# Hot tables and weights laid out by partition, fewer one-off transfers, and a different place for two batches of one-hots in a DLRM interaction tower

### What is the reference?

```python
B, F, D = 2048, 26, 128
e  = stack([tbl_f[ids[:, f]] for f in range(26)], axis=1)        # tables of 1000 to 125000 rows
sd = einsum('bfd,bd->bf', e, dense)
ss = einsum('bfd,bgd->bfg', e, e)
z  = concatenate([dense, sd, ss[:, iu, ju]], axis=1)             # 128 + 26 + 325 columns
h  = concatenate([z, dense], axis=1)                             # 607
h  = maximum(h @ W_top1 + b_top1, 0)                             # 607 x 512
h  = maximum(h @ W_top2 + b_top2, 0)                             # 512 x 256
y  = h @ W_top3                                                  # 256 x 1
```

### Which lines change?

Tables of the hot fields, W_top2, the pair rows of W_top1 and the small vectors are given to the kernel laid out as they stand in SBUF, by partition, so that a partition reads one long run; the zeroing of w1z and its many loads by line become one load. The order of the loads changes: the hot ids of the first pair come in two pieces, six tiles of the dense features come early and the rest last, tables are staged in other buffers (w1z, w2, dots and the late part of dense). ScalarE rounds six tables at once before the first hot batch, and the last one after that batch. In the first pair, VectorE makes the first one-hot batch of the second pair between the Gram copies of tile 0 and tile 1, and the second batch after those of tile 1.

```diff
--- before.py
+++ after.py
@@ (in build)
...
+    N1 = io["W_top1"].shape[1]
...
+    N2 = io["W2"].shape[1] * P // N1
...
+    EARLY = 6
...
+    chunks_of = {f: io[f"tbl_{f - 1}"].shape[1] // D for f in hot}
...
@@ -130,23 +137,20 @@
         rows = [sb(f"rows{u}", [P, len(cold) * D]) for u in range(2)]
         dense = sb("dense", [P, TILES * P])
         ident = sb("ident", [P, P])
-        stage = sb("stage", [P, CHMAX * D])
         parts = [sb(f"table_part{i}", [K, TABLE], fp32r) for i in range(2)]
         row_of = sb("row_of", [P, CHMAX], i32)
         row_of32 = sb("row_of32", [P, CHMAX])
-        hot_ids = sb("hot_ids", [K, ids_at[-1]], i32)
+        hot_ids = sb("hot_ids", [P, ids_at[-1]], i32)
         onehot = [sb(f"onehot{v}", [K, max(chunks[i] * wide[i] for i in range(v, NH, 2))], fp32r) for v in range(2)]
         feats = [sb(f"feats{u}", [P, P * PAD]) for u in range(2)]
 
         dots = sb("dots", [P, (NF - 1) * P])
         z = [sb(f"z{u}", [P, ZC * P]) for u in range(2)]
-        w1ab = sb("w1ab", [P, 2 * N1])
         w1d = sb("w1d", [P, N1])
         w1z = sb("w1z", [P, ZC * N1])
         w2 = sb("w2", [P, C1 * N2])
-        w3 = sb("w3", [P, C2])
-        b1 = sb("b1", [P, C1])
-        b2 = sb("b2", [P, C2])
+        vectors = sb("vectors", [P, C2 + C1 + C2])
+        w3, b1, b2 = vectors[:, 0:C2], vectors[:, C2:C2 + C1], vectors[:, C2 + C1:]
         h1 = sb("h1", [P, C1 * P])
         h2 = sb("h2", [P, C2 * P])
         h2w = sb("h2w", [P, P])
@@ -170,9 +174,9 @@
         ident_ready = sem("ident_ready")
         setup_done = sem("setup_done")
         w1d_ready = sem("w1d_ready")
-        w1z_zeroed = sem("w1z_zeroed")
         idx_staged = sem("idx_staged")
         dense_placed = sem("dense_placed")
+        first_hot_ids_loaded = sem("first_hot_ids_loaded")
         hot_ids_loaded = sem("hot_ids_loaded")
         tiles_begun = sem("tiles_begun")
         gathered = [[sem(f"gathered{u}_{i}") for i in range(NC)] for u in range(2)]
@@ -198,24 +202,16 @@
         stored = sem("stored")
 
         w1 = io["W_top1"]
+
+
         weight_loads = [
-            (w2[:, :].rearrange("p (c n) -> p c n", c=C1), io["W_top2"].rearrange("(c p) n -> p c n", p=P)),
-            (w3[:, :], io["W_top3"].rearrange("(c p) o -> p (c o)", p=P)),
-            (b1[:, :], io["b_top1"].rearrange("(c p) -> p c", p=P)),
-            (b2[:, :], io["b_top2"].rearrange("(c p) -> p c", p=P)),
+            (0, vectors[:, :], io["vectors"][:, :]),
+            (0, w1d[:, :], w1[0:D, :]),
+            (0, h1[:, :], w1[D + PAIRS:, :]),
+            (3, w1z[:, :], io["W1_pairs"][:, :]),
+            (4, w2[:, :], io["W2"][:, :]),
+            (HOT, dense[:, EARLY * P:], io["dense_by_tile"][:, EARLY * P:]),
         ]
-
-
-        for f0, width, g0, n, c, row in pieces:
-            for f in range(f0, f0 + width):
-                g = max(g0, f + 1)
-                if g < g0 + n:
-                    first = D + f * (NF - 1) - f * (f - 1) // 2 + g - f - 1
-                    at = row + (g - g0) * width + f - f0
-                    weight_loads.append((w1z[at:row + n * width:width, c * N1:(c + 1) * N1],
-                                         w1[first:first + g0 + n - g, :]))
-
-        weight_loads += [(w1ab[:, 0:N1], w1[0:D, :]), (w1ab[:, N1:], w1[D + PAIRS:, :])]
 
         block = ctx.enter_context(nc.Block())
 
@@ -237,14 +233,15 @@
 
 
 
-        staged = [rows[1][0:K, s * CHMAX * D:s * CHMAX * D + chunks_of[hot[s]] * D] for s in range(2)]
-        room = [(w1ab, 2 * N1), (dots, (NF - 1) * P), (stage, CHMAX * D)]
-        for f in hot[2:]:
+        staged, at = [], 0
+        for s, f in enumerate(hot):
             n = chunks_of[f] * D
-            home = next(i for i, (_, left) in enumerate(room) if left >= n)
-            tensor, left = room[home]
-            staged.append(tensor[0:K, left - n:left])
-            room[home] = tensor, left - n
+            if s in (2, 4, 7):
+                at = 0
+            home = (rows[1], rows[1], w1z, w2, dots, dots, dots, dense[:, EARLY * P:])[s]
+            at = 0 if s == 3 else at
+            staged.append(home[0:K, at:at + n])
+            at += n
 
         def last_h1p(c):
 
@@ -253,9 +250,9 @@
         def last_h2p(c):
             return (h2p, h1p)[c][:, 0:P]
 
-        def load_hot_ids(eng, k):
-            eng.dma_start(hot_ids[:, :], io["hot_ids"][bass.ds(k, 1), :].partition_broadcast(K)) \
-               .then_inc(hot_ids_loaded, 16)
+        def load_hot_ids(eng, k, first, last, loaded):
+            eng.dma_start(hot_ids[:, first:last], io["hot_ids"][bass.ds(k, 1), first:last].partition_broadcast(P)) \
+               .then_inc(loaded, 16)
 
         def pack_piece(eng, u, piece, done):
             f, width, g, n, c, row = piece
@@ -276,23 +273,21 @@
             ids_by_tile = io["ids"].rearrange("(p t) f -> p (t f)", p=P)
             sp.dma_start(ids[:, :2 * FIELDS], ids_by_tile[:, :2 * FIELDS]).then_inc(first_ids_loaded, 16)
 
-            load_hot_ids(sp, 0)
+            load_hot_ids(sp, 0, 0, ids_at[1], first_hot_ids_loaded)
             for s, f in enumerate(hot):
-                rows_by_chunk = io[f"tbl_{f - 1}"].rearrange("(c k) d -> k c d", k=K)
 
                 for k0, k1 in ((0, 112), (112, K)):
-                    sp.dma_start(staged[s][k0:k1].rearrange("k (c d) -> k c d", d=D), rows_by_chunk[k0:k1]) \
-                      .then_inc(table_loaded[s], 16)
+                    sp.dma_start(staged[s][k0:k1], io[f"tbl_{f - 1}"][k0:k1, :]).then_inc(table_loaded[s], 16)
+                if s == 1:
+                    load_hot_ids(sp, 0, ids_at[1], ids_at[-1], hot_ids_loaded)
                 if s == 3:
-                    sp.dma_start(ids[:, 2 * FIELDS:], ids_by_tile[:, 2 * FIELDS:]).then_inc(ids_loaded, 16)
-                    sp.dma_start(dense[:, :], io["dense_by_tile"][:, :]).then_inc(dense_loaded, 16)
-
-            sp.wait_ge(w1z_zeroed, 1)
-            with nc.allow_non_contiguous_dma(reason="biases and W_top3: a few words per partition, once"):
-                for i, (dst, src) in enumerate(weight_loads):
-                    if i == len(weight_loads) - 2:
-                        sp.wait_ge(split, HOT)
-                    sp.dma_start(dst, src).then_inc(weights_loaded, 16)
+                    sp.dma_start(dense[:, 0:EARLY * P], io["dense_by_tile"][:, 0:EARLY * P]) \
+                      .then_inc(dense_loaded, 16)
+            sp.dma_start(ids[:, 2 * FIELDS:], ids_by_tile[:, 2 * FIELDS:]).then_inc(ids_loaded, 16)
+            for tables, dst, src in weight_loads:
+                if tables:
+                    sp.wait_ge(split, tables)
+                sp.dma_start(dst, src).then_inc(weights_loaded, 16)
 
             def pack(u, t):
                 sp.wait_ge(gram_copied_dve, HALVES * (t + 1) + 2)
@@ -305,7 +300,7 @@
 
                     for v in range(2):
                         sp.wait_ge(onehot_ready[v], NH // 2 * (k + 1))
-                    load_hot_ids(sp, k + 1)
+                    load_hot_ids(sp, k + 1, 0, ids_at[-1], hot_ids_loaded)
                 pack(0, 2 * k)
                 if there(2 * k + 2):
                     pack(1, 2 * k + 1)
@@ -368,9 +363,14 @@
 
                 v, turn = slot_and_turn(k, i)
 
-                found = hot_ids[:, ids_at[i]:ids_at[i + 1]].rearrange("k (r n) -> k r n", r=ROWS)
+                found = hot_ids[0:K, ids_at[i]:ids_at[i + 1]].rearrange("k (r n) -> k r n", r=ROWS)
                 found = found[:, :, :wide[i] // ROWS]
-                if i == 0:
+                if isinstance(k, int) and k == 0:
+                    if i == 0:
+                        dve.wait_ge(first_hot_ids_loaded, 16)
+                    else:
+                        dve.wait_ge(hot_ids_loaded, 16)
+                elif i == 0:
                     dve.wait_ge(hot_ids_loaded, 16 * (k + 1))
                 if not isinstance(turn, int) or turn > 0:
 
@@ -382,7 +382,6 @@
                 made.then_inc(onehot_ready[v], 1)
 
             dve.sem_inc(gram_copied_dve, 2)
-            dve.memset(w1z[:, :], 0.0).then_inc(w1z_zeroed, 1)
             dve.wait_ge(first_ids_loaded, 16)
             stage_rows(0, 0)
 
@@ -453,9 +452,14 @@
                         split_step(hot.index(f))
                     make_onehot(0, i)
                 dve.wait_ge(ids_loaded, 16)
-                next_ids_and_tiles(0)
+                next_rows(0, 0)
+                copy_grams(0, 0)
+                make_onehot(1, 0)
+                next_rows(1, 0)
+                copy_grams(1, 1)
                 dve.wait_ge(weights_loaded, 16 * len(weight_loads))
-                dve.tensor_tensor(w1d[:, :], w1ab[:, 0:N1], w1ab[:, N1:], ALU.add).then_inc(w1d_ready, 1)
+                dve.tensor_tensor(w1d[:, :], w1d[:, :], h1[:, :], ALU.add).then_inc(w1d_ready, 1)
+                make_onehot(1, 1)
 
             def pair(k):
                 for i in range(2, NH):
@@ -529,16 +533,16 @@
                 for u in range(2):
```

(62 more changed lines are left out.)

### What did one profiled run look like?

One profiled execution on the slowest core, in us unless ns is written; L12 is line 12 of the kernel. 1 busy time (PEld: TensorE's weight loads), 2 busy tenths in 40 slices (PEclk: granted clock), 3 DMA queues, 4 the chain that ended last, 5 costly groups with the idle time before them and its releaser, 6 DMA issues.

```text
span 436.1 us, 8279 instructions
## 1 busy us (share of the span) xinstructions
PE 369.5 (85%) x3058; PEld 358.4 (82%) x3058; DVE 267.6 (61%) x498; ACT 208.2 (48%) x386; POOL 294.5 (68%) x314
## 2 busy tenths in 40 slices
PE   0185864479999999899989999999989998999797
PEld 0185764479988999899989998899889998999697
DVE  2789135736397818962696549682887179644153
ACT  0452571133574357445564367335835465445640
POOL 5787777575577777777777777777777777773010
PEclk9996996589999999999999999999999999999999
DMA  6894263122222252224222232225222522221000
GB/s 161 242 275 113 80 168 91 39 72 66 94 65 56 72 138 58 62 71 114 73 72 66 87 104 71 55 69 134 65 56 71 127 68 63 71 58 32 19 11 9
DMA packets 29012, 37.27 MB, mean 85 GB/s; under 512 B 8527, under 2 KB 22399, under 8 KB 28870
## 3 DMA queue, kind: packets, MB, share of 16 engines
q0 software_dynamic: 9824, 19.97, 19.1%
q1 hardware_dynamic: 18999, 17.05, 13.2%
q10 hardware_dynamic: 174, 0.07, 0.1%
HBM read 33.96 MB, written 0.01 MB: 78 GB/s over the span
## 4 chain that ended last, share of the span: by engine, by line
PE 55%; DVE 21%; SPq 12%; issue 5%; ACT 3%; DMA 3%; DVEq 0%
PE tp L579 23%; PE gp L609 17%; DVE onehot L381 15%; SPq L295 6%; SPq L284 6%; PE h1p L621 5%; PE h2p L631 4%; DVE dots L350 3%; DMA hot_ids<-in_hot_ids 3%; ACT feats L490 3%; PE tp L590 3%; PE h1p L619 2%; DVE h L401 1%; PE gp L712 1%; DVE h2w L405 0%
## 5 line engine op out<-in xcount | busy, mean ns | idle before, releaser
L328 POOL DMA_INDIRECT rows<-in_tbl,idx x304 | 291.9, 960 | 104.1 <-issue 89.9
L381 DVE TENSOR_SCALAR onehot<-hot_ids,row_of 125x516 fp32r<-125x516 int32 (+1 forms) x272 | 159.3, 659 | 41.3 <-PE tp L579 20.9
L609 PE MATMUL gp<-feats 128*123 128x104 f32 x1024 | 125.8, 280 | 27.5 <-DVE dots L350 16.9
L579 PE MATMUL tp<-onehot,table_part 125*128 125x256 f32 x928 | 124.2, 293 | 28.6 <-DVE table_part L431 19.9
L490 ACT ACTIVATE feats<-tp 128x256 f32<-128x256 f32 (+2 forms) x176 | 102.8, 727 | 90.4 <-PE tp L579 86.0
L609 PEld LDWEIGHTS gp<-feats 128*123 128x123 f32 x1024 | 119.5, 195 | 31.9 <-DVE dots L350 18.6
L579 PEld LDWEIGHTS tp<-onehot,table_part 125*128 125x128 f32 x928 | 117.9, 198 | 30.1 <-issue 24.3
L490 ACT ACTIVATE dots<-gp 27x208 f32<-27x208 f32 x128 | 76.1, 595 | 101.0 <-PE gp L609 99.7
L350 DVE COPY dots<-gp 27x208 f32<-27x208 f32 x128 | 73.9, 578 | 66.4 <-PE gp L609 64.4
L590 PE MATMUL tp<-ident,rows 128*128 128x128 f32 x304 | 46.5, 275 | 6.5 <-ACT feats L490 5.7
L621 PE MATMUL h1p<-z,w1z 126*128 126x128 f32 x360 | 50.0, 274 | 0.0
(11 more groups left out here) (39 smaller groups left out, 55.3 us busy)
## 6 DMA issues: line engine op xcount, KB each, us to landing
hot_ids<-in_hot_ids SPq DMA_DIRECT2D x8, 890.6 KB
rows<-in_tbl,idx POOLq DMA_INDIRECT x304
dots<-in_tbl SPq DMA_DIRECT2D x3, 448.0 KB
dense<-in_dense_by_tile SPq DMA_DIRECT2D x1, 1024.0 KB, 9.0
rows<-in_tbl SPq DMA_DIRECT2D x2, 448.0 KB
z<-dots SPq DMA_DIRECT2D x16, 39.0 KB
stage<-in_tbl SPq DMA_DIRECT2D x1, 560.0 KB
w<-in_W_top SPq DMA_DIRECT2D x1, 512.0 KB
```

What stands on the lines that cost most here:

```text
L328: pool.indirect_dma_start(rows[u][:, row_at[f] * D:(row_at[f] + 1) * D], None, io[f"tbl_{f - 1}"][:, :], bass.IndirectOffsetOnAxis(idx[u][ ...
L381: made = dve.tensor_scalar(to, found, row_of32[0:K, c:c + 1], None, ALU.is_equal)
L579: last = pe.matmul(tp[b][:, m * 2 * P:(m + 1) * 2 * P], part[:, rows_at:rows_at + D], onehot[v][:, hots:hots + 2 * P], start=c == 0 and n ...
L609: last = pe.matmul(gp[h % 2][0:P - PAD + NF, c * P:c * P + PER * (NF - 1)], feats[u][:, b * PAD:(b + PER - 1) * PAD + NF], batch[:, b:b + ...
```

### What were the times without the change?

| | |
|---|---|
| time, median of 3 runs | 436.18 us (434.47 to 437.59) |
| the profiled execution: time, span | 437.97 us, 436.1 us |
| busy PE, PE weight load | 369.5 us, 358.4 us |
| busy DVE, ACT, POOL | 267.6 us, 208.2 us, 294.5 us |
| mean granted TensorE clock | 0.964 |
| chain that ended last | PE 55%, DVE 21%, SPq 12%, issue 5%, ACT 3%, DMA 3% |
| SyncE's queue in that chain | L295 6%, L284 6% |
| DMA | 37.27 MB in 29012 packets, 8527 of them under 512 B |

### What was expected?

Two close chains were named, with GpSimd's gathers setting the end: last gather landed near 388 us, 24.3 us from the last transposes to the end, 412 to 413, plus two for the start: 415 us, range 410 to 423.

### Did it help?

Change in run time: -4.1%.

| | before | after |
|---|---|---|
| time, median | 436.0 us (434.47 to 437.59, 4 runs) | 418.5 us (416.83 to 419.3, 4 runs) |
| the profiled execution: time, span | 437.97 us, 436.1 us | 419.3 us, 417.5 us |
| mean granted TensorE clock | 0.964 | 0.975 |
| DMA packets | 29012 | 21248 |

The ratio is 0.9593, 95% interval 0.9548 to 0.9639: 17.5 us faster.

The account below looks back on a forecast made before the run.

Parts of the forecast that it names:

- The queue of small loads holds back the second pair's ids, and this goes: SyncE's queue at the start: W_top1's small transfers hold the second pair's ids until 56.90 us; the change removes nearly all this.
- TensorE's second pair starts at 64 to 70 us: Start of TensorE's second pair: from 90.70 us to 64 to 70 us, over 20 us earlier, with VectorE limiting the first pair.
- With the start out of the way the gathers set the end, near 412 us: GpSimd's 304 gathers at 1.256 us: last landed near 388 us, then 24.3 us from last transposes to end, 412 to 413.
- The sum: Whole kernel: 412 to 413 us by the gather chain, plus two for a less perfect start; forecast 415 us.
- The second pair's first batch between the Gram copies: VectorE, first pair: the second pair's first one-hot batch moves between two gram copies; no gain of its own was stated.
- Tables' transfers slow the gathers down, 456 us: First 38 gathers: long table transfers sharing DMA engines make each 2.4 us, adding 43 us, about 456 us; slower given 0.02.

### Why the time fell to 418.5 us and not further

The main cause of the gain is the load of W_top1's pair rows. In the kernel before, its many small transfers held SyncE's queue until 56.9 us, and the ids for the second pair, in the same queue, landed only at 70.3 us; VectorE made sixteen one-hots from them in 10.6 us, and TensorE, which stood 11.49 us in the middle of tile 1's Gram products, started its second pair at 90.70 us. The kernel before, SyncE's part of the chain that ended last (start us, us, what) and TensorE's timeline:

```profile
28.08 0.74 SPq L295
...
56.36 0.42 SPq L295
```

```profile
63.91 6.76 PE L609 MATMUL gp<-feats 128*123 128x104 f32 x32 [1.06 <-ACT feats L490]
82.16 6.21 PE L609 MATMUL gp<-feats 128*123 128x104 f32 x32 [11.49 <-DVE dots L350]
```

With that one load exchanged in the kernel before (and the zeroing of its buffer left out, which the load makes needless), the ids went out at 44.63 us, the second pair started at 78.27 us and the time was 424.64 us against 436.62: 12.0 of 17.5 us. The 12.43 us at the start of the second pair are the 11.49 us of the wait and 2.9 us on the Gram products of tile 1, which took 12.97 us at a granted clock of 0.52 and 0.58 on either side of the wait and 10.08 us at 0.69 in one piece, less 1.96 us by which they began later.

The remaining 5.5 us lie in the start of the first pair. That is read from the traces and not tested by a run of its own. The first one-hot batch began at 6.21 us instead of 13.27, behind a transfer of ids that was 259.5 KB instead of 890.6 KB; ScalarE rounded the first table at 9.25 us instead of 16.11, and the seventh 17.7 us later as against 17.9 us, so that the whole lead is there when the first table lands. These are the kernel before and the kernel after:

```profile
13.27 5.35 DVE L381 TENSOR_SCALAR onehot<-hot_ids,row_of 125x516 fp32r<-125x516 int32 x8 [9.00 <-DMA hot_ids<-in_hot_ids]
16.11 1.06 ACT L490 ACTIVATE table_part<-rows 125x1024 fp32r<-125x1024 f32 x1
34.03 1.27 ACT L490 ACTIVATE table_part<-stage 125x1280 fp32r<-125x1280 f32 x1 [0.34 <-DMA stage<-in_tbl]
50.68 7.10 PE L609 MATMUL gp<-feats 128*123 128x104 f32 x64 [1.07 <-ACT feats L490]
```

```profile
9.25 2.00 ACT L494 ACTIVATE table_part<-rows 125x1024 fp32r<-125x1024 f32 x2
43.47 7.10 PE L613 MATMUL gp<-feats 128*123 128x104 f32 x64 [1.07 <-ACT feats L494]
```

The Gram products of tile 0 began at 43.47 us, 7.2 us earlier than in the kernel before and 8.4 us earlier than with the one load alone (51.90 us); TensorE's wait for the gathered rows of tile 1 took part of that back, and 6.0 us were left at the start of the second pair. The layout of the hot tables has at most about a microsecond in it: with the tables alone left in rows the kernel took 419.72 us, and the seventh table was rounded at 26.89 us against 26.97. The short transfer of ids and the new order of the loads were not taken apart from each other.

The Trainium skill, page "DMA: Bandwidth & Descriptors", section "Specifications", gives 512 bytes as the least transfer for full rate. By that rule rows of 512 bytes should do as well as long runs, and the trace agrees: 27623 packets instead of 21248, and the last table at the same time.

Point by point:

- *The queue of small loads holds back the second pair's ids, and this goes.* Right, and shown by the kernel before with the pair rows in one load, 424.64 us.
- *TensorE's second pair starts at 64 to 70 us.* Missed: it started at 72.25 us. The estimate counted VectorE's work (its one-hots of the first pair ended at 36.3 us, where 35 was forecast) and left out that the first two tiles need 38 gathers in a row. These ended at 55.6 us, with 4.5 us of longer issues among them while the tables were loading (the longest 3.23 us where 0.95 is usual; 4.3 us together in the kernel before), and their rows were there at 58.66 us. TensorE had waited 3.9 us for them. The 64 Gram products of tile 1 then took 9.29 us at a granted clock of 0.74, where those of tile 0 had taken 7.10 us; the wait of 3.9 us does not explain the lower clock by itself, since they took 9.24 us behind a wait for rows of 0.37 us too, in the kernel with the sum of w1d made earlier. Another 2.3 us went to the last copy and the sum of w1d, the two blocks of W_top1 for the dense features, that TensorE waits for.
- *With the start out of the way the gathers set the end, near 412 us.* Not so in the kernel after, though the limit is near: with one gather less for a tile, 16 in all, and the last of them out 19 us earlier, the median fell by only 2.2 us, about what the two gathers fewer before the end of tile 1's rows are worth (2.5 us). From the second pair's start TensorE's chain decides, 345.25 us; it took 345.4 us in the kernel before, 345.2 with the pair rows in one load and 345.4 with the tables in rows. But the limit is right beside it: at tile 13 the gathered rows came 0.28 us late. When the sum of w1d was moved ahead, the second pair started at 67.20 us, and the time stayed at 418.35 us: TensorE then waited for gathered rows in four pairs, 0.45, 1.20, 1.68 and 2.45 us, and after the last one the granted clock was 0.53 for 7 us. With one gather less for a tile as well, those waits were gone and the time was 414.49 us. The forecast had the rule right, that 38 gathers at 1.25 us make 47.5 us and a pair on TensorE 46.9, so that each pair brings the gathers some 0.6 us nearer; it had the effect wrong, because the start came later than forecast and the distance was used up only in the last pair but one, tiles 12 and 13.
- *The sum.* 412.4 us for the span, plus two, gave 415, and 418.5 was measured, inside the range of 410 to 423. The step that failed is the choice of the chain: from 72.25 us TensorE's takes 345.25 us, while the forecast had the last transposes follow the last gather at 388 us, where they stood at 393.23 us with that gather's rows there near 390. The term that was too small is the start, 72.25 us against 67 in the middle of the forecast, 5 us. That the sum came so near is in part luck: by TensorE's chain too, a start at 67 us would have given 67 + 345.4 = 412.4 us, so the number could not tell the two chains apart, and the 2 us added for an imperfect start covered a part of the 5.
- *The second pair's first batch between the Gram copies.* It stood in the forecast without a price, and none was measured: with both batches in one piece the kernel took 418.54 us.
- *Tables' transfers slow the gathers down, 456 us.* Not so. Of the first 38 gathers four took more than 1.2 us, 4.5 us longer together; in the kernel before it was 4.3 us.

How long a gather takes to land bears on the distance between the two chains. The profile has 2.5 us from its issue to its landing. The Trainium skill, page "DMA: Bandwidth & Descriptors", section "Anatomy of one DMA — SWDGE (gpsimd) path", states a fixed cost of about 2.0 us plus the bytes at 436 GB/s; for 64 KB that is 2.15 us, an estimate from that page. The measured 2.5 us is somewhat more, and the measurement decides.

### What carries over to other kernels?

A queue that carries both one-off loads and the next step's inputs should have few loads ahead of those inputs: what counted here was how long the queue was held before the urgent load went out, 12 us of the 17.5, while the layout of the hot tables had at most about one in it. After a gain at the start, look for the stream that runs without a gap from the first microsecond to the last (here the gathers, 386.9 us of the span of 417.5) and compare its period with that of the chain: if it is the longer, its slack shrinks with every step, and further gains at the start end up as waits there. When the sum of w1d was made earlier, the second pair started 5.05 us earlier and the time moved by 0.15 us. Count such a stream's work in the start too, since no tile's Gram products can begin before its gathered rows are there.

### What did the runs show of the hardware that was not expected?

A short wait of TensorE can be followed by a cost larger than itself. In the kernel with the sum of w1d made earlier TensorE stood 2.45 us ahead of 293.53 us and the granted clock, 1.00 until then (2.4 GHz), was 0.53 from 295 to 302 us (near 1.2 GHz); sixteen layer-2 products and sixteen Gram products took 3.35 and 3.60 us against 1.97 and 1.94, 3.0 us more. The waits of 0.45, 1.20 and 1.68 us ahead of it had not done this: the first sixteen Gram products behind each took 1.94 us. Nor is it the length of the wait alone: with one gather less for a tile TensorE waited 2.30 us ahead of its second pair at 68.49 us, and the granted clock behind it was 1.00. The fall behind a wait for rows was seen once, in one execution.
